# Attention on one core: the order of the weighted sums and the second pair of scores in TensorE's queue

**Profiler page.** The page is one execution under the profiler, slowest core; times in us unless marked ns, Lnnn a source line. Parts: engine busy times, 40 slices in busy tenths (PEclk is TensorE's granted clock), DMA queues, the critical chain, the costliest instruction groups (busy, mean ns, idle before and its releaser), DMA issues. The chain is left out here.

```text
span 1374.7 us, 30682 instructions
## 1 busy us (share of the span) xinstructions
PE 1091.3 (79%) x12240; PEld 538.4 (39%) x12258; DVE 916.7 (67%) x1736; ACT 665.5 (48%) x1229; POOL 246.8 (18%) x371
## 2 busy tenths in 40 slices
PE   3888888888888877789677678888888867689676
PEld 2512222222222224577357422333333324477355
DVE  6498788787787606362895776677777706262895
ACT  1106666666666681662631005455555651563532
POOL 4302326236100002002000421222211002002000
PEclk9559999999999998999798856699999997999898
DMA  7100000000000000500000360000000010500001
GB/s 154 32 0 1 9 1 9 3 6 8 0 0 0 1 0 1 125 2 3 0 2 3 107 78 1 9 9 5 5 9 9 9 16 1 124 2 3 1 2 33
DMA packets 95169, 26.99 MB, mean 20 GB/s; under 512 B 68736, under 2 KB 94336, under 8 KB 94656
## 3 DMA queue, kind: packets, MB, share of 16 engines
q1 hardware_dynamic: 93728, 24.79, 9.2%
q10 hardware_dynamic: 1312, 0.43, 0.2%
HBM read 9.48 MB, written 5.24 MB: 11 GB/s over the span
## 5 line engine op out<-in xcount | busy, mean ns | idle before, releaser
L775 ACT ACTIVATE probs<-score 128x512 f32<-128x512 f32 (+3 forms) x896 | 436.7, 553 | 353.0 <-PE score L623 216.1
L805 DVE TENSOR_REDUCE mx<-unit 128x1 f32<-128x1024 f32 x256 | 301.2, 1219 | 35.3 <-PE unit L687 34.7
L687 PE MATMUL unit<-kt,qt_max 56*128 56x512 bf16 (+3 forms) x896 | 254.1, 397 | 66.2 <-DVE mx L801 28.9
L623 PE MATMUL score<-qt,kt 56*128 56x512 bf16 (+3 forms) x896 | 271.6, 370 | 29.0 <-ACT probs L775 23.9
L650 PE MATMUL weighted<-probs,v_aug 128*32 128x512 f32 (+3 forms) x1792 | 228.1, 582 | 11.0 <-ACT ysum L765 7.1
L801 DVE CUSTOM_DVE_ANT_0 masked<-unit,late 128x128 bf16<-128x128 f32 (+7 forms) x256 | 183.7, 755 | 43.9 <-PE unit L687 41.5
L687 PEld LDWEIGHTS unit<-kt,qt_max 56*128 56x128 bf16 x896 | 54.2, 96 | 289.9 <-DVE mx L805 127.8
L623 PEld LDWEIGHTS score<-qt,kt 56*128 56x128 bf16 x896 | 71.4, 94 | 144.5 <-ACT probs L775 109.0
L1284 ACT ACTIVATE diag<-bank 32x512 f32<-32x512 f32 (+1 forms) x96 | 59.2, 617 | 80.7 <-PE bank L1097 75.3
L1257 DVE TENSOR_TENSOR fb<-bank,weight 64x256 f32<-64x256 f32 x128 | 80.9, 632 | 8.5 <-PE bank L964 6.4
L1074 PE MATMUL bank<-diag,fa 128*64 128x256 f32 x512 | 66.5, 401 | 17.0 <-ACT diag L1284 13.1
(11 more groups left out here) (183 smaller groups left out, 1460.1 us busy)
## 6 DMA issues: line engine op xcount, KB each, us to landing
fa<-hid SPq DMA_DIRECT2D x64, 128.0 KB, 3.0
scratch_qkv<-rows SPq DMA_DIRECT2D x8, 384.0 KB, 3.1
qkv<-scratch_qkv SPq DMA_DIRECT2D x32, 96.0 KB, 3.1
x<-in_L_attn_a_x SPq DMA_DIRECT2D x4, 256.0 KB, 6.4
wd<-in_L_ffn_W_down SPq DMA_DIRECT2D x1, 1024.0 KB, 12.3
router_dn<-router_dn SPq DMA_DIRECT2D x1, 1024.0 KB, 6.7
scratch_y<-y SPq DMA_DIRECT2D x8, 128.0 KB, 4.5
yrows<-scratch_y SPq DMA_DIRECT2D x8, 128.0 KB, 2.1
```

What stands on the lines that cost most here:

```text
L623: ins = nc.tensor.matmul(score[u % 3][:, off:BANK], kt[par][rows, g // 2, kb * P:kb * P + P], qt[par][rows, g // 2, qh * BANK + off:(qh + ...
L687: ins = nc.tensor.matmul(ubuf[:, h:end], qt_max[rows, pair, t * P:t * P + P], kt[par_prep][rows, pair, h:end], start=True, stop=True)
L775: nc.scalar.activation(probs[:, u % NP, off:BANK], score[u % 3][:, off:BANK], ACT.Exp, scale=scale).then_inc(probs_ready, 1)
L805: nc.vector.reduce_max(mx[:, pair, t, g:g + 1], ubuf[:, 0:width], AXX).then_inc(unit_done, 1)
```

**Old kernel.**

- time, median of 3 (lowest to highest): 1374.48 us (1369.8 to 1383.75)
- profiled execution: its time, its span: 1376.58 us, 1374.7 us
- busy: TensorE, VectorE, ScalarE, GpSimd: 79%, 67%, 48%, 18% of the span
- mean granted TensorE clock: 0.905
- exponentials (L775): number, mean: 896, 0.553 us
- maxima, first attention (L805): number, mean: 256, 1.219 us
- masked maxima, second attention (L801): number, mean: 256, 0.755 us
- score matmul (L623): mean; distance of neighbours: 0.370 us; 0.22 us
- ScalarE idle for a score (L775, 110 to 500 us): 124.9 us
- VectorE idle for a product (L805, 110 to 500 us): 34.0 us

**Reference program.**

```python
def attention(x, Wq, Wk, Wv, ...):      # 16 heads of width 8
    q = (xn @ Wq + bq).reshape(B, T, H, D // H)
    k = (xn @ Wk + bk).reshape(B, T, H, D // H)
    v = (xn @ Wv + bv).reshape(B, T, H, D // H)
    attn = jnp.einsum('bnhd,bmhd->bnmh', q, k) * scale
    w = jax.nn.softmax(attn, axis=2)
    y = jnp.einsum('bnmh,bmhd->bnhd', w, v).reshape(B, T, D)

x = x + attention_a(layernorm(x))       # all keys
x = x + moe(layernorm(x))
x = x + attention_b(layernorm(x))       # causal
x = x + moe(layernorm(x))
```

**Modification.** In each slot the weighted sums of the slot before are issued between the first maximum jobs and the second pair of scores, instead of behind the second pair. The waits of each instruction stay as they are, and so do the queues of the other engines.

```diff
                 for slot in range(NS):
                     scores_of(pe, i, par, slot, first, (0, 1))
                     jobs_at(2 * slot)
-                    scores_of(pe, i, par, slot, first, (2, 3))
-
                     if slot:
                         weigh(pe, i, par, slot - 1, first)
                     elif not first:
                         weigh(pe, i - 1, 1 - par, NS - 1, False)
+                    scores_of(pe, i, par, slot, first, (2, 3))
                     jobs_at(2 * slot + 1)
```

**Effect.** Slower: a run takes 4.6% more time than it did.

With the weighted sums ahead of the second pair of scores the kernel takes 1441.79 us (median; 1429.57 to 1465.9) beside 1372.14 us of the kernel before in the same comparison: ratio 1.0462, 95% interval 1.0355 to 1.0569. It is slower by about 4.6%, above the range that was forecast. The profiled execution took 1438.1 us, with a span of 1436.3 us beside 1374.7 us; mean granted TensorE clock 0.879 beside 0.905.

What follows compares the result with a forecast made beforehand. No single engine was taken as full: TensorE's fixed order waits now for VectorE's maxima, now for ScalarE's exponentials. Terms -17 +12 +6 +4 = +5 us gave 1379 us, between 1362 and 1400.

Steps and rivals of the forecast that it cites:

- about 17 us gained: First attention: the sums fill the fourth score's wait for the exponential of the slot's first head; about 17 us gained.
- 12 us given back by ScalarE: ScalarE gets heads 2 and 3 about 1 us later; the next slot's second score waits for head 2; some 12 us lost.
- 6 us lost in the slots with the copy: First attention, 16 copy slots: the second pair stands behind the sums' wait for the copy, about 0.4 us each; 6 us.
- 4 us in the second attention: Second attention: hardly a wait for exponentials to remove, and narrow slots leave little between pairs; 4 us lost.
- maximum jobs keep their distance in the queue: VectorE's queue: the distance from one maximum job to the next stays, so VectorE is fed as before.
- the starved ScalarE: ScalarE sits idle as heads 2 and 3 come about 1 us later; this gives back some 12 us of the gain.
- the pair behind the copy: Copy slots: the second pair of scores stands behind the wait for ScalarE's copy, no longer under it; 6 us lost.
- the two terms: First attention: about 17 us gained from the fourth score's wait, and some 12 us given back through ScalarE's idle time.

**Why the prediction was wrong.**

The forecast was 1379 us: about 17 us gained as the sums fill a wait of the fourth score, 12 us given back by ScalarE, 6 us lost in the slots with the copy, and 4 us in the second attention. The measured ratio of 1.0462 is a loss of about 64 us.

**The main cause.** The second pair of scores, and with it half of ScalarE's work, was put behind the weighted sums. It costs in two places. In the slots in which ScalarE copies the sums, the pair now stands behind the wait for the copy, where it used to run under it: with the copy moved two exponentials earlier the new order fell from 4.6% to 1.5% over the kernel before, while the same move in the old order saved only 0.6%; with the old order put back in the copy slots alone it fell to 2.3%. In all other slots the sums lie on the ring that feeds ScalarE: the new order with the old one in the copy slots was 2.3% slower, and with the copy early in both orders the difference was 2.1 points. At about equal mean clock (0.904 or 0.905) single runs put the other slots at 20 us and the copy slots at 10 us, together close to the 32 us of the new order in every slot. The rest, about as much again, goes with a lower granted clock.

**What was right.** No work was added, and maximum jobs keep their distance in the queue. The prediction named both losing mechanisms, the starved ScalarE and the pair behind the copy. It said that the second attention had nothing to win, and the wait for exponentials there did rise (from 1.9 us in a stretch of 220 us to 6.1 us in one of 230 us).

**The step that failed first: a gain of 17 us with 12 us given back.** There was no gain. With the new order everywhere but in the copy slots, the first attention took 393.1 us from the first to the last copy, beside 380.5 us before, at a granted clock of 1.00 nearly throughout: a net loss of 12.6 us where the two terms make a net gain of 5 us. The wait of the scores for exponentials was 16.0 us in 390 us before and 21.7 us in 420 us after. The fourth score now comes late enough for the exponential of head 0, but the next slot's second score waits for that of head 2. Counting single waits hid the ring that they are part of. Before, the ring is: sums, first pair, exponential of head 0, fourth score, sums. Its slots, where no maximum jobs run beside (the last quad of the first attention):

```profile
502.25 1.07 PE L650 MATMUL weighted<-probs,v_aug 128*32 128x512 f32 x8
...
503.67 2.06 ACT L775 ACTIVATE probs<-score 128x512 f32<-128x512 f32 x4 [0.33 <-PE score L623]
...
504.64 1.07 PE L650 MATMUL weighted<-probs,v_aug 128*32 128x512 f32 x8
```

That is 2.39 us a slot with ScalarE idle for 0.33 us of it. The same slots of the kernel after:

```profile
533.54 1.21 PE L650 MATMUL weighted<-probs,v_aug 128*32 128x512 f32 x8
...
535.12 2.06 ACT L774 ACTIVATE probs<-score 128x512 f32<-128x512 f32 x4 [0.47 <-PE score L623]
...
536.08 1.21 PE L650 MATMUL weighted<-probs,v_aug 128*32 128x512 f32 x8
```

2.54 us, ScalarE idle 0.47 us. The sums have become longer too, 1.21 us for 1.07, as they come so soon behind the second pair's exponentials that the last head's group waits for its own: ScalarE's four exponentials of 532.58 us end at 534.65 us, the second of them at about 533.65 us, after the sums' start at 533.54 us. With maximum jobs beside, slots that went at 2.64 us go at 2.82 us.

**The copy slots: 0.4 us each, 6 us in all.** The size holds at full clock: with the new order in the copy slots only, a quad of the first attention took 53.6 us instead of 53.0 us, so 0.3 us for each copy. (The first attention has 15 such slots, not 16: the last copy stands behind the last slot.) But the kernel as a whole was 1.2% slower (16 us) in those runs. What was missing is the clock for the larger part: in the profiled run the last quad of the second attention took 36.8 us at a granted clock of 0.52, beside 24.8 us at 0.93 before.

**The second attention: 4 us.** It was 22.0 us, in the trace. At full clock a quad went from 36.9 to 38.3 us (copies at 991.48 and 1028.37 us before, 991.30 and 1029.64 us after), by estimate about 10 us over seven quads. The last quad, with no maximum jobs to run beside, went from 24.8 to 38.1 us, nearly all of it at the lower clock (a mean of 0.52).

**What was left out altogether: the granted clock.** The prediction priced everything at full clock, and it gave no reason for that. The first attention had 1.00 throughout before the change. After the change, a group of sums behind the copy took 1.89 us where it takes 1.06 us at full clock, and the mean clock of the profiled run fell from 0.905 to 0.879. The size of this term can be read from runs at equal clock: the kernel before took 1379.58 us at 0.904, and the new order with the wait for the copy filled with further matmuls took 1411.96 us at 0.905. So by an estimate from single runs some 32 us of the loss are the order itself, and the rest, about as much, goes with the clock. The kernel after points the same way without the filling: 1429.57 us at 0.889 and 1445.48 us at 0.874 are 10.6 us for each 0.01, which would put it at about 1414 us at 0.904. The kernel before by itself went from 1361.74 us at 0.922 to 1380.29 us at 0.903, which is about 10 us for each 0.01 of mean clock.

**What stays open.** Why the clock falls more often. In the first attention after the change it falls seven times, in or near copy slots, behind an idle time of TensorE of 1.14 or 1.15 us (1.6 us in the last quad), and moving the copy or keeping the old order there brought the mean of the profiled run from 0.879 to 0.902 and 0.906. Filling that idle time with matmuls left one fall of five in the first seven quads and took their stretch from 365.3 to 356.4 us, so there one trace against one speaks for the wait for the copy as what brings the falls. But in the last quad of the first attention and in the second attention the filled kernel was at the lower level for longer, and its mean stayed at 0.871 to 0.905 by run, so the rest has no shown cause. Nor is the length of an idle time the whole of it. The kernel before has waits of up to 1.1 us in the first attention too, at a granted clock of 1.00. And with the new order in the copy slots only, TensorE waited up to 1.15 us there in each quad, and the clock fell once in the first attention. The Trainium skill, page "TensorE: Matmul & The Clock Gate", section "A second HAM failure mode: psum-queue depth-cycling", tells of a kernel whose frequent small idle times between groups of matmuls made the clock go up and down. This trace agrees in kind: TensorE's waits in the first attention are at most 1.6 us, and the clock goes between 1.00 and 0.50. Nor is it settled how much the last quads have of the loss: with the old order there the kernel was 3.7% slower, with an interval that overlaps that of the whole change.

**What to carry to other kernels.**

Before moving a long block of one engine's queue across a short one, write down the ring that passes through both engines (here pair, exponential, next pair, sums) and add up its length in each order; a wait that the move removes is worth nothing if the block lands on the ring that feeds the other engine. Look above all at the rare slots with one more step in them: what used to run under a wait there must not be moved behind it, and if it must, the step that is waited for is moved ahead first (here the copy, two exponentials earlier). And price a lengthened wait of TensorE with the clock in mind, by comparing runs at equal mean clock.

**What the runs showed of the hardware that was not expected.**

The time of one and the same kernel follows TensorE's mean granted clock closely: 1361.74 us at 0.922, 1369.78 us at 0.913 and 1380.29 us at 0.903 for the kernel before; 1429.57 us at 0.889 and 1445.48 us at 0.874 for the kernel after. A change of order that adds no work moved this mean by 0.03 or so, and about half of its cost went with it.
